# Turning and normalising the last tile of a quad two steps later

### Which function is being tuned?

```python
scores = jnp.clip(jnp.einsum('bhqd,bhkd->bhqk', Q, K), -80.0, 80.0)   # d = 12: 8 content, 4 rotary
scores = jnp.where(causal, scores, -jnp.inf)
weights = jax.nn.softmax(scores / jnp.sqrt(12), axis=-1)
attn = jnp.einsum('bhqk,bhkd->bhqd', weights, V)
```

### What was edited?

The last tile of the quad before is turned (TensorE) and normalised (VectorE) in step 5 of the next quad, counted from 0, where it was in step 3. Its evacuation stays in step 1. The other tiles keep their places.

```diff
 EVACUATE, TURN, NORMALISE = 1, 3, 3
+TURN_PREV = 5
...
                 if s == EVACUATE and not prev:
                     evacuate(q - 1, NT - 1)
-                if s == NORMALISE and not prev:
+                if s == TURN_PREV and not prev:
                     normalise(q - 1, NT - 1)
                 if t > 0 and nth == EVACUATE:
                     evacuate(q, t - 1)
...
                 t, nth, _, _ = STEPS[s]
-                if s == TURN and not first:
+                if s == TURN_PREV and not first:
                     turn(q - 1, NT - 1)
                 if t > 0 and nth == TURN:
                     turn(q, t - 1)
```

### What does the profiler show before the change?

The page is one execution under the profiler, slowest core; times in us unless marked ns, Lnnn a source line. Parts: engine busy times, 40 slices in busy tenths (PEclk is TensorE's granted clock), DMA queues, the critical chain, the costliest instruction groups (busy, mean ns, idle before and its releaser), DMA issues. The chain is left out here.

```text
span 436.6 us, 8088 instructions
## 1 busy us (share of the span) xinstructions
PE 388.0 (89%) x2554; PEld 173.1 (40%) x2554; DVE 356.5 (82%) x791; ACT 329.8 (76%) x436; POOL 148.5 (34%) x180
## 2 busy tenths in 40 slices
PE   4997999999999999999998999978868899999980
PEld 2762332223322222332322333222326667777760
DVE  5897987889987889987889988899756897959533
ACT  2366999998999999899999898967545645555550
POOL 4177113235210144410153400046157641818230
PEclk9996999999999999999999999999888999999995
DMA  5167296954510121410112200000000000000000
GB/s 145 34 190 205 76 303 191 285 175 133 140 36 0 36 72 36 108 36 0 36 47 62 72 2 0 2 2 2 0 3 0 2 1 2 24 1 24 2 24 24
DMA packets 18822, 27.62 MB, mean 63 GB/s; under 512 B 4420, under 2 KB 10052, under 8 KB 18788
## 3 DMA queue, kind: packets, MB, share of 16 engines
q0 software_dynamic: 7472, 15.48, 13.3%
q1 hardware_dynamic: 11324, 11.81, 9.3%
HBM read 19.93 MB, written 7.34 MB: 62 GB/s over the span
## 5 line engine op out<-in xcount | busy, mean ns | idle before, releaser
L605 ACT ACTIVATE p_sb<-ps 128x1024 f32<-128x1024 f32 (+3 forms) x320 | 258.0, 924 | 27.0 <-PE ps L1020 26.2
L779 DVE TENSOR_SCALAR p_sb<-p_sb 128x1024 f32<-128x1024 f32 x192 | 135.9, 724 | 24.5 <-ACT p_sb L605 23.6
L1039 PE MATMUL ps<-p_sb,v_quad 128*9 128x512 f32 (+3 forms) x1280 | 150.5, 543 | 5.6 <-DVE p_sb L779 5.4
L1020 PE MATMUL ps<-q_st,k_st 48*128 48x512 f32 (+3 forms) x640 | 123.1, 437 | 12.1 <-ACT p_sb L605 10.1
L1020 PEld LDWEIGHTS ps<-q_st,k_st 48*128 48x128 f32 x640 | 53.9, 186 | 130.4 <-ACT p_sb L605 119.3
L456 POOL DMA_DIRECT2D k_st<-k_parts x64 | 41.4, 657 | 56.3 <-PE ps L1020 49.0
L783 DVE SCALAR_TENSOR_TENSOR p_sb<-p_sb,msk 128x256 f32<-128x256 f32 x128 | 55.4, 443 | 5.1 <-ACT p_sb L605 4.7
L442 POOL TENSOR_TENSOR rstd<-var_eps,neg_half 128x4 f32<-128x4 f32 x14 | 17.5, 1251 | 102.5 <-DVE var_eps L681 102.4
L660 ACT ACTIVATE gf<-ps,sc_sb 128x512 f32<-128x512 f32 x32 | 22.0, 688 | 36.1 <-PE ps L1115 36.1
L448 POOL DMA_DIRECT2D q_st<-q_parts x32 | 20.6, 673 | 70.4 <-PE ps L1020 56.5
L786 DVE TENSOR_SCALAR p_sb<-p_sb 128x768 f32<-128x768 f32 (+2 forms) x96 | 40.7, 424 | 0.0
(11 more groups left out here) (116 smaller groups left out, 387.0 us busy)
## 6 DMA issues: line engine op xcount, KB each, us to landing
k_st<-k_parts POOLq DMA_DIRECT2D x64, 96.0 KB, 2.6
q_st<-q_parts POOLq DMA_DIRECT2D x32, 192.0 KB, 3.6
q_parts<-part SPq DMA_DIRECT2D x32, 64.0 KB
k_parts<-part SPq DMA_DIRECT2D x32, 64.0 KB
w_hi<-in_h POOLq DMA_DIRECT2D x1, 2048.0 KB, 13.7
w_all<-in_h SPq DMA_DIRECT2D x1, 2048.0 KB, 16.6
x_sb<-in_x SPq DMA_DIRECT2D x4, 256.0 KB, 4.0
q_parts<-part SPq DMA_DIRECT2D x32, 32.0 KB
```

Source lines behind the costliest of these rows:

```text
L605: act.activation(p_sb[:, s % PBUF, 2 * half:2 * half + 2, c0:], ps[:, slot:slot + 2, c0:], ACT.Exp, scale=SCALE).then_inc(exp_done, 1)
L779: i = dve.tensor_scalar(p, p, LO, HI, ALU.max, ALU.min)
L1020: i = pe.matmul(ps[:, 2 * SLOT[h] + j, c0:], k_st[rows, kb // NB, key:key + 128], q_st[rows, t, half * TILE + c0:(half + 1) * TILE], start ...
L1039: i = pe.matmul(ps[32 * j:32 * j + VW, B_ACC + t % 2, c0:], v_quad[:, kb, j, :], p_sb[:, s % PBUF, 2 * (j % 2) + j // 2, c0:], start=(nth ...
```

### How fast was the old version?

| what | before |
|---|---|
| median of three runs | 440.43 us (437.99 to 440.75) |
| the profiled execution's own time | 438.41 us |
| its span | 436.6 us |
| TensorE matmul (PE) busy | 388.0 us (89%) |
| VectorE (DVE) busy | 356.5 us (82%) |
| ScalarE (ACT) busy | 329.8 us (76%) |
| mean granted TensorE clock | 0.968 |
| 114 to 173 us: PE, DVE, ACT busy | 56.58, 51.93, 57.40 us of 59 |

### Did it help?

Slower: a run takes 1.4% more time than it did.

The changed kernel takes 444.96 us (median of 4 runs, 443.93 to 449.75) against 439.31 us (4 runs of the kernel before, 437.99 to 440.75). The ratio is 1.0142, with a 95% interval of 1.0094 to 1.0191: it is slower by about 6 us.

A forecast was written before the change was run, and what follows sets the result against it. TensorE and ScalarE were both taken to run nearly without a gap, so a delay of either is kept. Three boundaries at +1.31 us net make +3.9 us on 440.4; the forecast was 444.2 us, range 441.8 to 446.2.

The forecast's parts named there:

- the normalisation sets the start of the product: Step 6: the next quad's second tile's first product starts no sooner than 3.80 + 0.69 + 0.68 = 5.17 us, before 3.28.
- the earlier scores of step 4: Quad boundary: moving the turn behind step 5's fourth tile product lets step 4 start 0.58 us sooner, at each of three.
- the scores of step 7 are held behind the product: Step 7: TensorE works in order, so these scores wait behind the late product and come too late for the exponentials.
- ScalarE cannot win it back: After the late scores of step 7: ScalarE, already waiting 0.22 us for scores at 185.07, has no reserve.
- the net cost of a boundary: Each of three quad boundaries: 5.17 - 3.28 - 0.58 = +1.31 us, with no work added or removed.
- the clock of TensorE I take as unchanged: Whole kernel: TensorE's clock assumed the same as before the change, with no time added for it.
- The likeliest case: Whole kernel: time within 1% of the kernel before, chance 0.62; slower by over 1% had 0.35.
- The way to the other side: Boundaries: ten back-to-back exponentials hide TensorE's wait entirely, leaving only the sooner step 4, 3 x 0.58 us, giving 438.7 us.

### Why was the prediction right or wrong?

The main cause of the loss is a late product on TensorE: 4.0 of the 5.5 us that the kernel lost in the stretch that holds the three boundaries between quads. The first product of the next quad's second tile, in step 6, shares its bank with the last tile, and so waits for a normalisation that the change puts on VectorE behind both clips of step 5. It waited 1.9 us at each of three boundaries, 5.7 us in all, where it had not waited before; the turn moved out of the way of step 4 gives back 0.58 us at each. With the normalisation moved ahead of those clips and the turn left where the change put it, the wait shrank to 0.3 us and the kernel took 436.4 us, where the kernel before took 439.7 (only 0.8 us of that gain lie in that stretch, the rest is open); between the clips it was 0.98 us and the kernel 439.9 us; with the turn put back and the normalisation left late it was 1.9 us and the kernel 451.0 us, more than the changed kernel's 445.0 as the 0.58 us at each boundary were gone and TensorE's clock fell four times. The loss follows the place of the normalisation.

The prediction was 444.2 us, slower by 0.9%; measured were 445.0 us and 1.4% (0.9 to 1.9). That the time is met within 0.8 us is in part luck: the prediction started from 440.4 us for the kernel before, which came out at 439.3, and it forecast 3.8 us of loss where about 6 were measured. Its own terms add up to 440.43 + 3 x 1.31 = 444.4 us, 0.2 above the forecast, which changes nothing. Point by point:

- That the normalisation sets the start of the product, at 5.17 us after the first exponential of step 4, held: it was 5.24 us. Adding up what stands ahead of the product in VectorE's list (the second clip, then the normalisation) was enough for that.
- That the earlier scores of step 4 give 0.58 us a boundary held: ScalarE's wait for them fell from 1.24 to 0.65 us.
- That the scores of step 7 are held behind the product, and that ScalarE cannot win it back, held: it idled 1.58 us ahead of them, and the net cost of a boundary was 1.34 us for a predicted 1.31. The Trainium skill, page "PSUM — Partial Sum Buffer", section "Engine vs sequencer instructions", says that matmuls start and complete in program order; the trace agrees, as those scores start at 184.51 us behind a product that starts at 183.53, though the exponential that frees their buffer had ended near 182 us.
- The step that failed is "the clock of TensorE I take as unchanged". The prediction put no term for it into its sum. The granted clock fell to 1.2 GHz once among the three boundaries in each of two profiles of the changed kernel, at the third in one and at the first in the other, and a fall cost 1.5 us. In the stretch that holds the boundaries the kernel lost 5.5 us: 4.0 by the late product and 1.5 by the clock. The profile of the kernel before has no fall there.
- The likeliest case was put within 1%, and the measured ratio of 1.014 lies beyond it. The missing term is enough to carry it over: 4.0 us are 0.9% of 439.3, and 5.5 us are 1.3%. What is left up to 1.4% lies outside the stretch and is not explained.
- The way to the other side, that the run of exponentials hides TensorE's wait and the kernel gets faster by the sooner step 4, did not happen: the run, ten long before, broke off after six.

Why the clock falls stays open. In one profile each of the three kernels whose product came in time or waited less than 1 us (the kernel before, the normalisation ahead of the clips, the normalisation between them) it fell at none of 9 boundaries. In five profiles with the normalisation behind both clips it fell at 8 of 15. But with extra matmuls in the wait, so that TensorE had only gaps of 0.5 us, it still fell at 3 of 6, two of these falls coming before the late product began; and once it fell 13 us ahead of a late product, behind waits that the kernel before has too. So the falls come more often where the product is late, but the idle time of 1.9 us in one piece is not what they need. The profiles are few, and executions without one differ too: ten runs with the normalisation between the clips took 439.1 to 444.1 us.

### What carries over to other kernels?

Work that frees a buffer has a deadline: the first instruction that needs the buffer, in the order of its engine. Before moving such work later, find that instruction and count what stands ahead of the freeing work on its own engine; here two clips made 1.9 us of wait, one made 1.0, and none 0.3. Where TensorE runs nearly without a gap, a forecast of added waits wants a term for its clock, in the price and the number of falls that rows at the lower level show, and not the assumption that the clock stays.

### What did the runs show of the hardware?

- The granted clock fell within a few microseconds of waits of 1.9 us on TensorE, but not behind each of them, and at another boundary in another execution of the same kernel.
- It also fell behind gaps of 0.3 to 0.5 us: at 244 us with the normalisation late and the turn back in step 3, where the same gaps in the kernel before brought no fall, and at the second boundary of the changed kernel with extra matmuls, where a product of 1.05 us took 1.90.
- A fall in this attention loop cost about 1.5 us, by the changed kernel's boundaries with and without it (68.7 us from one boundary's reciprocal to the next, 70.3 with a fall); four falls in another kernel cost 6.1 us together. With extra matmuls and the turn back in step 3 two falls cost 4.7 us, so the price is not a constant.
- From the normalisation of the second tile in the last quad to the end, where all the kernels run the same code, the time lay between 169.8 and 174.0 us in eight profiles.
